# Attention output projection held transposed and summed pair by pair with split float32r products, value products in the side banks, side work in a new order

### What is the reference?

```python
# x: (16, 512, 128); 16 heads of 64; w_qkv (128, 3072), w_out (1024, 128), W_fc (512, 128), W_proj (128, 512)
def attn(x):
    q, k, v = heads(split(x @ w_qkv))
    sim = q * 64**-0.5 @ k.T - |i - j| * slope[h]        # causal: masked where j > i
    return merge(softmax(sim) @ v) @ w_out + b_out
def ffn(x):
    y = square(relu(x @ W_fc.T)) @ W_proj.T
    for _ in range(5):                                   # mem starts at 0
        mem = 0.9 * mem + y - (mem > 1)                  # spikes: mem > 1
    return mean(spikes)
x = x + 0.5 * ffn(layernorm(x))
x = x + attn(layernorm(x))
x = x + 0.5 * ffn(layernorm(x))
```

### What does the change do?

- The output projection no longer runs in four side tiles. For each pair, `accumulate` adds three float32r products of 512 columns (`wo_hi` x `att_hi`, `wo_lo` x `att_hi`, `wo_hi` x `att_lo`) to the transposed output of the whole batch element in one PSUM bank, the one that held the value products.
- After eight pairs ScalarE copies that bank to `outT` (`out_copy`), and the side tile `ot` turns it with four transposes; one VectorE addition over all four tiles makes `x2` in place of four.
- The value products are side tiles now (`pv`, one in each slot). ScalarE copies each to `att_hi`, and VectorE subtracts to make `att_lo`.
- `w_out` is split in the head by a ScalarE copy and a GpSimd subtraction.
- `SIDE`, the beats of transposes and spike steps, the order of parts within a beat on TensorE and ScalarE, and the slot of the store are new; the third block's spike steps run on into slots 8 and 9, that is, into the next batch element. The ring of transposed probabilities has 10 places in place of 8.

```diff
-TRING = 8
-TBEAT = [[1, 2, 4, 5, 5]] * PAIRS
-PVBEAT = [4] * PAIRS
-PEORDER = [["DPT", "TPD", "TDP", "PTD", "TPD", "PTD"]] * PAIRS
-ACTORDER = [["STAE"] * BEATS] * PAIRS
+TRING = 10
+TBEAT = [
+    [1, 2, 2, 5, 5],
+    [1, 1, 3, 3, 5],
...
+]
+ACCBEAT = [7, 6, 6, 6, 6, 6, 11, 11]
+OUTEV = (2, 1)
+PEORDER = [
+    ["DTA", "TDA", "TAD", "DTA", "ADT", "TAD"],
...
+]
+ACTORDER = [
+    ["STE", "STE", "SET", "TES", "TES", "SET"],
...
+]
 SIDE = [
...
-    (6, 0, "k", 0, 0), (6, 1, "y3", 0, -1), (6, 1, "y3", 1, -1), (6, 1, "q", 0, 0), (6, 3, "t2", 0, 1),
-    (6, 5, "v", 0, 0),
-    (7, 0, "v", 1, 0), (7, 1, "q", 0, 1), (7, 2, "k", 0, 1),
...
+    (6, 0, "k", 0, 0), (6, 1, "y3", 0, -1), (6, 1, "q", 0, 0), (6, 3, "y3", 1, -1), (6, 4, "pv", 0, 0),
+    (6, 4, "t2", 0, 1),
+    (7, 0, "q", 0, 1), (7, 1, "v", 0, 0), (7, 2, "k", 0, 1), (7, 3, "pv", 0, 0), (7, 4, "v", 1, 0),
 ]
+SPIKE3 = [(6, 4), (6, 4), (7, 0), (7, 1), (7, 1), (7, 2), (7, 3), (7, 3), (7, 5), (8, 4), (9, 0), (9, 1), (9, 2), (9, 4)]
...
-            def out_tile(dst, t, b, par):
-
-                pe.wait_ge(s_att, pair_no(b, PAIRS - 1))
-                for m in range(PAIRS):
-                    mm = pe.matmul(dst[:, 0:C], attT[:, att_at(m, par), t * P:(t + 1) * P], wo[:, m, :],
-                                   start=(m == 0), stop=(m == PAIRS - 1))
+            def accumulate(b, p):
+
+                pe.wait_ge(s_att, pair_no(b, p))
+                if p == 0:
+                    wait(pe, s_outT, b)
+                rows, halves = wo_hi[:, p, :], (att_hi[:, p % 2, :], att_lo[:, p % 2, :])
+                pe.matmul(out_bank[:, :], rows, halves[0], start=(p == 0), stop=False)
+                pe.matmul(out_bank[:, :], wo_lo[:, p, :], halves[0], start=False, stop=False)
+                pe.wait_ge(s_attlo, pair_no(b, p))
+                pe.matmul(out_bank[:, :], rows, halves[1], start=False, stop=(p == PAIRS - 1)).then_inc(s_acc, 1)
+
+            def out_turn(dst, b):
+
+                pe.wait_ge(s_outT, b + 1)
+                for t in range(NT):
+                    mm = pe.transpose(dst[:, t * P:(t + 1) * P], outT[:, t * P:(t + 1) * P], ident[:, :])
                 mm.then_inc(s_out, 1)
...
+            def attention_low(bank, b, p):
+                dve.wait_ge(s_att, pair_no(b, p))
+                dve.tensor_tensor(att_lo[:, p % 2, :], bank[:, :], att_hi[:, p % 2, :].bitcast(F32), ALU.subtract).then_inc(s_attlo, 1)
...
-            def att_out(b, p, par):
+            def att_out(bank, b, p):
 
                 act.wait_ge(s_pv, pv_no(b, p, NT - 1))
-                if p == 2:
-                    wait(act, s_out, b * NT)
-                act.copy(attT[:, att_at(p, par), :], pv_bank[:, :]).then_inc(s_att, 1)
+                back, q = before(b, p, 2)
+                wait(act, s_acc, pair_no(back, q))
+                act.copy(att_hi[:, p % 2, :], bank[:, :]).then_inc(s_att, 1)
+
+            def out_copy(b):
+                act.wait_ge(s_acc, pair_no(b, PAIRS - 1))
+                wait(act, s_out, b)
+                act.copy(outT[:, :], out_bank[:, :]).then_inc(s_outT, 1)
```

More of the change, by code:

```diff
@@ L36 @@
 TNEEDS = [max(SEG_TILE[h, i] for h, j in runs for i in range(j, NT)) for runs in TRUNS]
-TRING = 8
-TBEAT = [[1, 2, 4, 5, 5]] * PAIRS
-ATTBEAT = [4] * PAIRS
-PVBEAT = [4] * PAIRS
-PEORDER = [["DPT", "TPD", "TDP", "PTD", "TPD", "PTD"]] * PAIRS
-ACTORDER = [["STAE"] * BEATS] * PAIRS
+TRING = 10
+TBEAT = [
+    [1, 2, 2, 5, 5],
+    [1, 1, 3, 3, 5],
+    [1, 1, 4, 5, 5],
+    [1, 2, 4, 5, 5],
+    [1, 2, 2, 5, 5],
+    [0, 2, 3, 4, 5],
+    [1, 1, 4, 5, 5],
+    [1, 1, 3, 3, 5],
+]
[3 more added lines that the diff above has]
+    ["DTA", "TDA", "TAD", "DTA", "ADT", "TAD"],
+    ["TDA", "ATD", "TDA", "DAT", "TDA", "ATD"],
+    ["ATD", "ATD", "DAT", "TDA", "TDA", "ATD"],
+    ["ADT", "TDA", "TAD", "TDA", "TDA", "DAT"],
+    ["TAD", "TDA", "DAT", "ATD", "TDA", "ATD"],
+    ["TAD", "ADT", "DTA", "ATD", "TDA", "ATD"],
+    ["ADT", "TDA", "DAT", "TDA", "ATD", "ATD"],
+    ["DTA", "ADT", "DAT", "ATD", "TDA", "ADT"],
+]
+ACTORDER = [
+    ["STE", "STE", "SET", "TES", "TES", "SET"],
+    ["SET", "STE", "SET", "STE", "TES", "SET"],
+    ["TSE", "STE", "TES", "STE", "STE", "STE"],
+    ["SET", "SET", "STE", "SET", "STE", "SET"],
+    ["STE", "STE", "SET", "TSE", "ETS", "STE"],
+    ["SET", "STE", "STE", "STE", "EST", "STE"],
+    ["ETS", "SET", "STE", "SET", "EST", "SET"],
+    ["TSE", "STE", "TSE", "SET", "TSE", "STE"],
+]
 PVORDER = [0, 1, 2, 3]
@@ L58 @@
 SIDE = [
-    (0, 1, "k", 0, 0), (0, 1, "q", 0, 0), (0, 4, "v", 0, 0), (0, 4, "t1", 0, 1), (0, 5, "v", 1, 0),
-    (1, 0, "fc1", 0, 1), (1, 1, "k", 0, 0), (1, 2, "q", 0, 0), (1, 4, "fc1", 1, 1), (1, 4, "fc1", 2, 1),
-    (1, 5, "out", 0, -1),
[9 rows of a table removed]
-]
-FIRST = [(1, "q"), (1, "k"), (0, "q"), (0, "k")]
[L74 to L78, removed]
[13 rows of a table added]
+]
+SPIKE1 = [(2, 4), (3, 2), (3, 4), (3, 4), (4, 0), (4, 1), (4, 2), (4, 4), (4, 5), (5, 0), (5, 4), (5, 4), (6, 0), (6, 1)]
+SPIKE3 = [(6, 4), (6, 4), (7, 0), (7, 1), (7, 1), (7, 2), (7, 3), (7, 3), (7, 5), (8, 4), (9, 0), (9, 1), (9, 2), (9, 4)]
+LN1 = dict(stats=(0, 0), aggregate=(0, 3), rstd=(0, 3), normalise=(0, 4))
+LN2 = dict(stats=(6, 1), aggregate=(6, 2), rstd=(6, 2), normalise=(6, 4))
+LN3 = dict(stats=(2, 2), aggregate=(2, 4), rstd=(2, 4), normalise=(2, 4))
+FIRST = [(1, "q"), (1, "k"), (0, "q"), (0, "k")]
+STORE = 2
 def macaron_kernel(nc: bass.Bass, x, w_qkv, w_out, b_out, w_fc, w_proj, out):
@@ L90, in macaron_kernel @@
         banks = [ctx.enter_context(nc.psum_tensor(f"bank{i}", [P, 512], F32)) for i in range(8)]
-        score_bank, turn_bank, pv_bank, side_bank = banks[0:3], banks[3:5], banks[5], banks[6:8]
-        last_out_bank = side_bank + score_bank[0:2]
+        score_bank, turn_bank, out_bank, side_bank = banks[0:3], banks[3:5], banks[5], banks[6:8]
         first_bank = turn_bank + side_bank
@@ L111, in macaron_kernel @@
         wv_lo = sb("wv_lo", [P, INNER], F32R)
-        wo = sb("wo", [P, PAIRS, C])
+        wo_hi = sb("wo_hi", [P, PAIRS, C], F32R)
+        wo_lo = sb("wo_lo", [P, PAIRS, C], F32R)
         wfc_hi = sb("wfc_hi", [P, F], F32R)
@@ L149, in macaron_kernel @@
         probT = sb("probT", [P, TRING, N])
-        attT = sb("attT", [P, PAIRS + 2, N])
+        att_hi = sb("att_hi", [P, 2, N], F32R)
+        att_lo = sb("att_lo", [P, 2, N], F32R)
+        outT = sb("outT", [P, N])
         twice_view = queries[:, 1, :, :, :].rearrange("p h l n -> p (h l n)")
@@ L158, in macaron_kernel @@
         w_raw = prob[:, :, :, :].rearrange("p a h n -> p (a h n)")[:, 0:3 * INNER]
+        wo_raw = prob[:, :, :, :].rearrange("p a h n -> p (a h n)")[:, 3 * INNER:4 * INNER]
         dist = probT[:, 5, :]
@@ L172, in macaron_kernel @@
         s_scores, s_biased, s_exp, s_rsum, s_norm = (sem(n) for n in ("s_scores", "s_biased", "s_exp", "s_rsum", "s_norm"))
-        s_turned, s_turned_out, s_pv, s_att = (sem(n) for n in ("s_turned", "s_turned_out", "s_pv", "s_att"))
+        s_turned, s_turned_out, s_pv, s_att, s_attlo = (sem(n) for n in ("s_turned", "s_turned_out", "s_pv", "s_att", "s_attlo"))
         s_q, s_qhi, s_qlo, s_k, s_khi, s_klo, s_v, s_vals = (
@@ L184, in macaron_kernel @@
         s_wvlo, s_wtwice, s_dup, s_dup_hi, s_first = sem("s_wvlo"), sem("s_wtwice"), sem("s_dup"), sem("s_dup_hi"), [sem("s_first0"), sem("s_first1")]
+        s_acc, s_outT, s_wohi, s_wolo = (sem(n) for n in ("s_acc", "s_outT", "s_wohi", "s_wolo"))
         s_out, s_x1, s_x1b, s_x2, s_x3 = (sem(n) for n in ("s_out", "s_x1", "s_x1b", "s_x2", "s_x3"))
@@ L248, in freed @@
                 return s_ysb[int(kind[1])], b * 2 + (i + 1)
-            return s_x2, b * NT + (i + 1)
+            if kind == "pv":
+                bb, pp = before(b, s, 2)
+                return s_attlo, pair_no(bb, pp)
+            return s_x2, b + 1
         def last_user(n, b, offsets):
@@ L254, in last_user @@
                 s, _, kind, i, off = SIDE[m]
-                if m % 2 == n % 2 and off in offsets:
+                if m % 2 == n % 2 and off in offsets and (kind != "pv" or exists(*before(b, s, 2))):
                     return freed(kind, i, b + off, s)
@@ L258, in last_user @@
             s, _, kind, i, off = SIDE[m]
-            assert kind in "qk"
+            if b == 0:
+                return s_first[0], 2
             return freed(kind, i, b - 1 + off, s)
-        def att_at(p, par):
-            return PAIRS + p if p < 2 and par else p
         def run(eng, slot, head, tail):
             head()
[L269 to L276, removed]
+            for b in range(B):
+                for s in range(PAIRS):
+                    slot(b, s, b % 2, tuple(off for off in (-2, -1, 0, 1) if 0 <= b + off < B))
             tail()
@@ L353, in slots @@
                         place(*((b, s + 1) if s < PAIRS - 1 else (b + 1, 0)))
-                if not isinstance(b, int) or b > 0:
-                    store_x(b - 1)
+                    if s == STORE and b > 1:
```

(128 more changed lines are left out.)

### What does the profiler show before the change?

One profiled execution on the slowest core, in us unless ns is written; L12 is line 12 of the kernel. 1 busy time (PEld: TensorE's weight loads), 2 busy tenths in 40 slices (PEclk: granted clock), 3 DMA queues, 4 the chain that ended last, 5 costly groups with the idle time before them and its releaser, 6 DMA issues.

```text
span 1645.2 us, 34916 instructions
## 1 busy us (share of the span) xinstructions
PE 1580.9 (96%) x10932; PEld 1294.8 (79%) x10932; DVE 1180.6 (72%) x4264; ACT 1295.4 (79%) x3468; POOL 948.1 (58%) x1252
## 2 busy tenths in 40 slices
PE   6899999999999999999999999999999999999996
PEld 5777878788787887878788787887878788787875
DVE  6575886858778586785858769586785858768565
ACT  5787887878878787887878878788887878878782
POOL 2555665656656566565656656566565656656451
PEclk9899999999999999999999999999999999999999
DMA  2444554444545444544444545444544444544540
GB/s 85 99 105 103 106 113 97 103 91 99 118 88 122 89 92 100 116 104 96 99 105 94 123 88 113 90 100 100 116 101 94 100 107 96 113 90 103 107 87 14
DMA packets 80054, 163.17 MB, mean 99 GB/s; under 512 B 12800, under 2 KB 30848, under 8 KB 79744
## 3 DMA queue, kind: packets, MB, share of 16 engines
q1 hardware_dynamic: 79872, 160.94, 45.1%
HBM read 6.88 MB, written 4.19 MB: 7 GB/s over the span
## 4 chain that ended last, share of the span: by engine, by line
PE 78%; DVE 11%; DMA 4%; issue 4%; ACT 1%; SPq 1%; POOL 0%; POOLq 0%; DVEq 0%; ACTq 0%
PE bank L430 13%; PE bank L415 13%; PE bank L401 8%; PE bank L402 8%; PE bank L381 7%; PE bank L475 7%; PE bank L483 7%; PE bank L382 6%; PE bank L385 6%; DMA queries<-queries 4%; DVE drive L680 2%; DVE negsc L620 2%; DVE spikes L677 1%; DVE queries L741 1%; DVE negmem L683 1%
## 5 line engine op out<-in xcount | busy, mean ns | idle before, releaser
L1030 POOL TENSOR_TENSOR prob<-prob,rsum 128x512 f32<-128x512 f32 (+3 forms) x1024 | 761.9, 760 | 629.6 <-DVE rsum L629 628.6
L888 ACT ACTIVATE prob<-negsc,negmax 128x512 f32<-128x512 f32 (+3 forms) x1024 | 575.8, 565 | 107.6 <-DVE negmax L620 101.6
L620 DVE CUSTOM_DVE_ANT_0 negsc<-bank,alibi 128x512 f32<-128x512 f32 (+3 forms) x1024 | 466.4, 474 | 0.7 <-PE bank L402 0.3
L899 ACT COPY probT<-bank 128x512 f32<-128x512 f32 x640 | 362.9, 588 | 64.1 <-PE bank L415 63.9
L401 PE MATMUL bank<-keys,queries 128*128 128x256 f32 (+2 forms) x1024 | 347.1, 350 | 30.7 <-issue 26.6
L629 DVE RECIPROCAL rsum<-sums 128x1 f32<-128x1 f32 (+1 forms) x768 | 121.3, 158 | 353.0 <-PE bank L402 335.1
L415 PE MATMUL bank<-ident,prob 128*128 128x128 f32 x2560 | 364.3, 273 | 0.7 <-POOL prob L1030 0.7
L415 PEld LDWEIGHTS bank<-ident,prob 128*128 128x128 f32 x2560 | 301.0, 140 | 25.4 <-POOL prob L1030 4.0
L402 PE MATMUL bank<-keys,queries 128*128 128x256 f32 (+2 forms) x1024 | 318.6, 325 | 0.0
L430 PE MATMUL bank<-probT,vals 128*64 128x512 f32 (+3 forms) x2048 | 303.9, 439 | 2.3 <-ACT probT L899 2.3
L430 PEld LDWEIGHTS bank<-probT,vals 128*64 128x64 f32 x2048 | 135.5, 136 | 161.2 <-issue 135.6
(11 more groups left out here) (102 smaller groups left out, 2219.9 us busy)
## 6 DMA issues: line engine op xcount, KB each, us to landing
queries<-queries SPq DMA_DIRECT2D x381, 256.0 KB, 2.9
keys<-k_lo SPq DMA_DIRECT2D x254, 128.0 KB, 2.6
keys<-keys SPq DMA_DIRECT2D x127, 128.0 KB, 2.3
x_in<-in_L_attn_x_dram SPq DMA_DIRECT2D x16, 256.0 KB, 3.2
out_dram<-x SPq DMA_DIRECT2D x15, 256.0 KB, 2.4
prob<-in_L_attn_w_qkv_dram SPq DMA_DIRECT2D x1, 1536.0 KB, 9.2
wo<-in_L_attn_w_out_dram SPq DMA_DIRECT2D x1, 512.0 KB, 10.5
probT<-in_L_ffn_W_fc_dram SPq DMA_DIRECT2D x1, 256.0 KB, 3.3
```

The lines of the kernel that those rows point to most:

```text
L620: ins = dve.tensor_tensor_reduce(negsc[:, k % 3, col:col + WIDTH[i]], src, alibi[:, 2 * p + h, N - WIDTH[i]:N], 1.0, MASKED, ALU.add, ALU.min,
L888: ins = act.activation(prob[:, p % 2, h, PCOL[i]:PCOL[i] + WIDTH[i]], negsc[:, k % 3, col:col + WIDTH[i]], ACT.Exp, bias=negmax[:, p % 2, ...
L899: act.copy(probT[:, turn_slot(p, t), :], turn_bank[(len(TRUNS) * p + t) % 2][:, :]).then_inc(s_turned_out, 1)
L1030: ins = pool.tensor_tensor(pr, pr, rsum[:, p % 2, seg:seg + 1].to_broadcast([P, WIDTH[i]]), ALU.mult)
```

### How long did it take before?

| | before |
|---|---|
| median of 3 runs | 1647.11 us (1646.47 to 1648.98) |
| the profiled execution's own time | 1647.01 us |
| span in the profile | 1645.2 us |
| TensorE busy | 1580.9 us (96%), 10932 matmul instructions |
| ScalarE busy | 1295.4 us (79%) |
| VectorE busy | 1180.6 us (72%) |
| GpSimd busy | 948.1 us (58%) |
| TensorE's granted clock, mean | 0.991 of full speed |
| chain that ended last, by engine | PE 78%, DVE 11%, DMA 4%, issue 4% |

### What happened to the run time?

Change in run time: -2.2%.

| | before | after |
|---|---|---|
| median | 1647.47 us (4 runs) | 1610.96 us (4 runs, 1609.39 to 1612.31) |
| ratio of the times | | 0.9777, 95% interval 0.976 to 0.9794 |
| span in the profile | 1645.2 us | 1610.0 us |
| TensorE's granted clock, mean | 0.991 | 0.992 |

The account below looks back on a forecast made before the run. The prediction took TensorE to bound the kernel (1580.9 us busy of 1645.2). In us: 1647 - 13 (TensorE work) - 10 (regained wait) + 6 (new waits) + 4 (tail) = 1634, range 1614 to 1656.

Parts of the forecast that it names:

- The work on TensorE: On TensorE, 109 us of output tiles go, 90 us of sums and 6 us of transposes come: about 13 us less.
- the sum's terms for waits: TensorE's waits in the forecast: 10 us given back ahead of score products, 6 us of new waits allowed.
- The regained wait: Ahead of score products: moving a batch element's last query product one beat earlier gives back 10 of 26.6 us.
- The new waits: Side banks take 48 tiles per batch element in place of 43, VectorE gains subtractions: 6 us of new TensorE waits.
- The way to the other side: Value products hold side banks longer: 0.3 us at 128 pairs adds 38 us, giving 1670 us; chance of slower 0.19.
- The tail: At the kernel's end: a serial chain from copy to residual, plus late spike steps, adds 4 us.

### Why was the prediction wrong?

**The main cause of the measured outcome.** The change takes 36.5 us off (1647.47 to 1610.96). 1.3 us of it are in the tail. Between the first and the last score product the time fell by 33.8 us, and adding up the distances between the starts of TensorE's rows gives, as an estimate, 19 us less waiting, 10 to 11 us less work and 4 us less in surcharges between kinds of products. Waiting fell because the waits for copied queries at the start of each batch element went (29.8 us in the view of waits), while the new layout brought only 16 us of others. That it brought so few is due to TensorE's new order of parts within a beat, chosen slot by slot. With the orders of TensorE and ScalarE made uniform in the changed kernel (side tiles behind the transposes but for the first beat, the pair's sum last) it took 1665.1 us; with only ScalarE's made uniform it took 1610.6, so TensorE's order is worth 54 us there. With the beats of the transposes uniform as well it took 1650.3 us: the new projection and the new table of side work gain nothing with either of these two uniform schedules. Others weren't tried. At the place that the traces show best, the order puts work that is ready (the pair's sum) ahead of a side tile whose PSUM bank is still being evicted.

**The work on TensorE was sized about rightly.** The prediction replaced 64 output tiles of 1.70 us by 128 sums of 0.70 us and 16 groups of transposes of 0.36 us, 13 us less. After the change a sum takes 0.70 us where nothing is in its way (843.55 to 844.25 in its timeline); the mean from start to start over 124 sums is 0.76 us, as 31 of them bear the surcharge for coming from transposes and 14 have a wait for a side bank behind them. What such work is worth wasn't settled: it was taken to leave the time one for one. With one product of each sum left out, 30 us of TensorE, the changed kernel took 1596.8 us, only 14 us less, and the wait of side tiles for `att_lo` rose from 2.4 to 5.7 us. So TensorE is the busiest engine and yet not the only limit. How much of the 13 us arrived could not be isolated: the new sum takes the bank of the value products, so it can't be had without moving them to the side banks.

**The step that failed is the sum's terms for waits: 10 us regained, 6 us of new ones.** The prediction gave back 10 of the 26.6 us that TensorE waited ahead of score products, by one moved query product and with no reason for 10. All 26.6 us went, and 3.2 us listed as waits for the DMA of queries with them, 29.8 us. All other waits of the view rose from 3.0 to 19.4 us, 16 us in place of 6. The two together made 13.4 us where the prediction had 4, and by the distances between starts 19 us, since some delays are too short for the view; one of them, of 0.3 us in each batch element behind the last feed-forward tiles, is 5 us. The tail is a third term with the wrong sign.

**The regained wait.** The prediction named its cause, late copies of the queries, and that holds in part: with the query product put back one beat in the changed kernel 10.7 us returned, and with them a wait ahead of the first score product (6.0 us in 18 waits). The rest isn't isolated. With that product put back, 9.5 us pass from it to the batch element's first score product before any waiting, against 7.4 us in the kernel before, since a value projection and the beat's transposes now stand behind it and not ahead. The move isn't a gain by itself either. Made alone in the kernel before, it cut that wait from 26.6 to 9.3 us and made the kernel 8 us slower (1657.2), since 10.6 us of waits for ScalarE's evictions and 7.6 us for GpSimd's products came elsewhere.

**The new waits.** The largest, 11.5 us, isn't one for a side bank, which the prediction had in mind. TensorE waits some 0.8 us in each batch element for `xn`, whose normalisation now comes later, and whose 128 VectorE instructions take 507 ns on average in place of 362. No run isolates why.

**The way to the other side was real.** It said that value products hold a side bank through a copy and a subtraction on two in-order queues. Its 1670 us don't follow from its own terms: 1647 - 13 + 4 + 38 gives 1676 us. The kernels with uniform orders bear the mechanism out: 1650 and 1665 us, with waits for `att_lo` up from 2.4 to 12.2 us in the second. The table of orders is the answer to it, and the prediction had no term for that. The Trainium skill, page "Perfetto Trace Analysis", section "Optimizing Tensor Performance", says that independent matmul groups should rotate through different PSUM banks so that evictions overlap the next group. The traces here agree only in part: with 48 tiles on two banks the rotation alone left the uniform order at 1665 us, and the same tiles on the same banks took 1611 us in the fitted order.

**The tail** was to cost 4 us and gave 1.3 back (41.5 to 40.2 us behind the last score product). The late spike steps ran there while the last transposes and value products did.

**A reason found afterwards explains little.** The new order has fewer transposes directly followed by a float32 product (96 against 191); such a place costs 0.17 us with a value product behind it and 0.08 us with another float32 tile. But other changes of kind came, and all surcharges together fell by only some 4 us. With that number cut to 81 in the kernel before, by putting value products ahead of transposes, they fell by 1 us and the time rose by 18 us to 1667.4: a value product costs 0.09 us to enter behind a score product of 256 columns, the transposes behind it cost more, and side tiles waited more.

### What carries over to other kernels?

When a change rewrites the order tables of a schedule with in-order queues, treat the order as a term of its own: list for each side tile what its bank waits for and what stands ahead of it, in both orders. An engine at 97% can still owe half of any work saved to short waits; a run with one product left out measures that. And single moves out of a fitted schedule can mislead: here two of them, aimed at real waits and surcharges, each made the kernel slower.

### What did the runs show of the hardware?

- The first float32r product of 512 columns behind transposes takes 0.32 us in place of 0.23 (843.00 to 843.32, against 843.55 to 844.25 for three), whether it is a score product, a projection or the first of a pair's sum; behind a float32r product it costs nothing extra.
- The last of four transposes takes 0.17 us more with value products behind it (0.53 us for the group in place of 0.355, at 123 places of the kernel before) and 0.08 us more with another float32 tile behind it.
- One of 10 runs of a kernel had a mean granted clock of 0.942 where the others had 0.992 to 0.995, and took 1662 us in place of 1650; its profile shows 0.95 in every stretch from 200 to 1600 us, and nothing in its program differed.
